# Delta tail: routing order, twenty paired block slots, single tail stores

### Which function is being tuned?

```python
x = x + linear_attention(layernorm(x))      # x: 8 x 512 x 128, 16 heads of 64
x = x + ffn(layernorm(x))
x = x + delta_memory(layernorm(x))          # sequential fast-weight memory, q, k, v, beta from h
x = x + ffn(layernorm(x))

def ffn(h):                                 # 8 experts, the two best of each token
    g = softmax(h @ Wr); top2_w, top2_idx = top_k(g, 2); top2_w = top2_w / sum(top2_w)
    hid = relu(einsum('bsh,ehf->bsef', h, W1)); expert_out = einsum('bsef,efh->bseh', hid, W2)
    return sum(take_along_axis(expert_out, top2_idx) * top2_w)

def delta_memory_step(W, k, v, q, beta):    # in order over the batch axis, 16 heads
    W = W + (beta * (v - W @ k)) outer k
    return W, W @ q
# then @ w_o.T, and layer_norm(h + attn_out, ln_g, ln_b)
```

### What does the change do?

Half-group two is placed ahead of the solving of group three, and half-group four is routed in the last mixing (in the words of the change, "five's", counted from one). Sends are grouped: one half-group at a time between scatters. The bias `ln_b` is added to x by GpSimd. Block and result slots grow from 12 to 20, with one semaphore for two slots; W1 loads are placed eight blocks behind the fetches; filler tails are stored one at a time. In the first stage the loads of x from the third on wait for the RF and W_out blocks.

```diff
-SLOTS, HID_SLOTS, W1_SLOTS, W1_AHEAD = 12, 4, 6, 4
+SLOTS, HID_SLOTS, W1_SLOTS, W1_AHEAD = 20, 4, 6, 4
-A_FULL, A_TAILS = 40, 37
-B_FULL = (24, 40)
+A_FULL, A_TAILS = 40, 31
+B_FULL, B_TAILS = (24, 40), 32
...
# SP, first stage, loads of x
                 if t == 1:
...
+                    wait_apart(sp, weights.blk_in, 64, K.passed)
# GpSimd, first expert layer
-                elif 11 <= j < 11 + 2 * NT:
+                elif j == 10:
                     route_slot(LAST - 1)
-                    router.send_one(pool, LAST - 1, j - 11)
+                    router.send(pool, LAST - 1)
-                elif 20 <= j < 20 + 2 * NT:
+                elif j == 16:
                     route_slot(LAST)
-                    router.send_one(pool, LAST, j - 20)
+                    router.send(pool, LAST)
# VectorE, last body of the first stage: table parts 0 | 1, 2 | 3 move ahead; scale_last(0) ahead of part 3
...
+    def of_pair(self, q, rounds):
+        whole = sum(j % SLOTS // 2 == q for j in range(BLOCKS))
+        return 16 * (self.n_use * whole + min(2 * rounds, whole))
     def fetch(self, sp, j):
...
-        if b >= SLOTS:
-            sp.wait_ge(self.F["y_stored"][u], b // SLOTS * 16)
+        if j >= SLOTS:
+            sp.wait_ge(self.F["y_stored"][u // 2], self.of_pair(u // 2, j // SLOTS))
...
# SP, second expert layer
             for j in range(BLOCKS):
-                if j >= 4:
-                    ffn.load_w1(sp, j)
                 if j == B_FULL[0]:
+                    w1_until(B_FULL[0])
                     wait_apart(sp, block_table.table_ready, 2, K.passed)
                     router.sent_all(sp, (3, 3))
-                elif j == B_FULL[1] - 3:
-                    block_table.store_tails(sp)
                 elif j == B_FULL[1]:
+                    w1_until(B_FULL[1])
...
                 ffn.fetch(sp, j)
+                w1_until(min(max(j - 7, min(j + 1, W1_SLOTS)), W1_LOADED))
+                if 0 <= j - B_TAILS < EXPERTS:
+                    block_table.store_tail(sp, j - B_TAILS)
# GpSimd, delta memory and second expert layer
+            def shift(m):
+                pool.wait_ge(S["h_ready"], m + 1)
+                pool.tensor_tensor(x_group(m), x_group(m), C["ln_b"]..., ALU.add).then_inc(S["shifted"], 1)
...
+            send(2)
+            ln_out.root(pool, C["minus_half"], 2)
             for i in range(2 * NT):
                 if i == NT:
-                    ln_out.root(pool, C["minus_half"], 2)
-                router.send_one(pool, route(2), i)
-            send(3)
-            root(4)
+                    root(4)
+                router.send_one(pool, route(3), i)
             root(5)
+            ln_out.root(pool, C["minus_half"], 3)
+            send(4)
             for j in range(BLOCKS):
                 ffn.scatter(pool, j)
-                if j == 2:
-                    ln_out.root(pool, C["minus_half"], 3)
-                elif j == 8:
+                if j == 3:
                     root(6)
-                elif j == 14:
-                    root(7)
-                for r, first in ((4, 3), (5, 10), (6, 20), (7, 28)):
-                    if first <= j < first + 2 * NT:
-                        router.send_one(pool, route(r), j - first)
+                    for i in range(2 * NT):
+                        if i == NT:
+                            root(7)
+                        router.send_one(pool, route(5), i)
+                elif j == 11:
+                    send(6)
+                elif j == 18:
+                    send(7)
# TensorE: rank(3) after the last values; turn(4), score(4) in the last mixing at p = 5, 6; rank(4) after block 0
-                for r, at in ((5, (4, 5, 9)), (6, (17, 18, 20)), (7, (22, 23, 26))):
+                for r, at in ((5, (2, 3, 7)), (6, (11, 12, 16)), (7, (19, 20, 22))):
# VectorE
             solve(3, 0)
             choose(2)
+            place(2)
             for i in range(1, SOLVE_PARTS):
                 solve(3, i)
-            place(2)
+            choose(3)
             residual(2)
             output_statistics(2)
-            choose(3)
             build(3, 0)
+            place(3)
             build(3, 1)
             output_normalize(2)
...
             route_statistics(4)
+            block_table.part(dve, 0, 0)
+            block_table.part(dve, 0, 1)
             route_normalize(4)
+            block_table.part(dve, 0, 2)
+            block_table.part(dve, 0, 3)
...
+            choose(4)
+            route_statistics(5)
             residual(3)
+            output_statistics(3)
# in the block loop: place(4) at j = 1 (3 before), choose(5) 5 (7), place(5) 8 (10), table 1 at 11 to 16 (12 to 15),
# place(6) 18 (21), place(7) 23 (27), table 2 at 24 to 27 (28 to 31)
```

More of the change, by code:

```diff
@@ L311, in store_unused, with store_tail @@
         sp.dma_start(self.rows[UNUSED:UNUSED + P, :], self.C["filler"][:, :]).then_inc(self.filler_stored, 16)
[L313 to L317, removed]
+    def store_tail(self, sp, e):
+        if e == 0:
+            sp.wait_ge(self.tail_ready, 1)
+        end = sp.value_load(self.C["tail"][0:1, e:e + 1], min_val=e * REGION, max_val=e * REGION + TOKENS)
+        sp.dma_start(self.rows[bass.ds(end, P), :], self.C["filler"][:, :]).then_inc(self.filler_stored, 16)
     def tails_stored(self, sp):
@@ L728, in linear_attention @@
         phiq_flat = phiqT[LAST % 2 - 1][:, :, :].rearrange("p a n -> p (a n)")
[L729 to L732, removed]
         rn_flat = rn_wide[:, :, :].rearrange("p a n -> p (a n)")
-        homes["blk"] = rn_flat[:, 0:F["blk"]]
-        block_table = BlockTable(K, C, "f", rows, rn_flat[:, F["blk"]:F["blk"] + 1280], ((0, A_FULL), (A_FULL, BLOCKS)))
+        o, W = F["w1_now"] + F["blkT"], F["hidT"]
+        wide_y = (phiq_flat.shape[1] - W) // DIM
+        homes = {"w1_now": phik_flat[:, 0:F["w1_now"]], "blkT": phik_flat[:, F["w1_now"]:o], "hidT": phiq_flat[:, 0:W],
+                 "blk": [rn_flat[:, u * ROW:(u + 1) * ROW] for u in range(ExpertLayer.BLOCK_SLOTS)],
+                 "y": [phiq_flat[:, W + u * DIM:W + (u + 1) * DIM] for u in range(wide_y)]
+                 + [phik_flat[:, o + u * DIM:o + (u + 1) * DIM] for u in range(ExpertLayer.BLOCK_SLOTS - wide_y)]}
+        block_table = BlockTable(K, C, "f", rows, rn_flat[:, ExpertLayer.BLOCK_SLOTS * ROW:][:, 0:1280], ((0, A_FULL), (A_FULL, BLOCKS)))
         ffn = ExpertLayer(K, C, ctx, "f", 0, rows, parts, homes, wide_bank[0:2], ring, wide_bank[2:4])
@@ L780, in _ @@
             for j in range(BLOCKS):
-                if j == A_TAILS:
-                    block_table.store_tails(sp)
+                if 0 <= j - A_TAILS < EXPERTS:
+                    block_table.store_tail(sp, j - A_TAILS)
                 if j == A_FULL:
@@ L1098, in body @@
                     router.placed(dve, t - 2)
+                if last:
+                    block_table.part(dve, 0, 0)
                 dve.wait_ge(kv_ready, 3 * t + 3)
@@ L1184 @@
 class ExpertLayer:
-    FLOATS = {"blk": SLOTS * ROW, "blkT": HID_SLOTS * P, "hidT": HID_SLOTS * FC * P, "y": SLOTS * DIM,
-              "w1_now": W1_SLOTS * FF}
+    BLOCK_SLOTS = SLOTS
+    FLOATS = {"blkT": HID_SLOTS * P, "hidT": HID_SLOTS * FC * P, "w1_now": W1_SLOTS * FF}
     def __init__(self, K, C, ctx, tag, n_use, rows, parts, homes, t_bank, hid_bank, y_bank):
         self.K, self.C, self.rows, self.parts = K, C, rows, parts
-        self.first = n_use * BLOCKS
+        self.first, self.n_use = n_use * BLOCKS, n_use
         self.w_in = C["w_in"][n_use]
[L1195 to L1202, removed]
+        self.blk, self.y = homes["blk"], homes["y"]
+        self.blkT = homes["blkT"].rearrange("p (u c) -> p u c", u=HID_SLOTS)
+        self.hidT = homes["hidT"].rearrange("p (u f n) -> p u f n", u=HID_SLOTS, f=FC)
+        self.w1_now = homes["w1_now"].rearrange("p (u c) -> p u c", u=W1_SLOTS)
         self.t_bank, self.hid_bank, self.y_bank = t_bank, hid_bank, y_bank
@@ L1219, in slot @@
     def slot(self, j):
-        b = self.first + j
-        return b, b % SLOTS
+        return self.first + j, j % SLOTS
+    def of_pair(self, q, rounds):
+        whole = sum(j % SLOTS // 2 == q for j in range(BLOCKS))
+        return 16 * (self.n_use * whole + min(2 * rounds, whole))
     def fetch(self, sp, j):
@@ L1228, in fetch @@
         row = sp.value_load(self.C["table"][0:1, 0, j:j + 1], min_val=0, max_val=UNUSED)
-        if b >= SLOTS:
-            sp.wait_ge(self.F["y_stored"][u], b // SLOTS * 16)
-        sp.dma_start(self.blk[:, u, :], self.rows[bass.ds(row, P), :]).then_inc(self.F["blk_in"][u], 16)
+        if j >= SLOTS:
+            sp.wait_ge(self.F["y_stored"][u // 2], self.of_pair(u // 2, j // SLOTS))
+        sp.dma_start(self.blk[u], self.rows[bass.ds(row, P), :]).then_inc(self.F["blk_in"][u // 2], 16)
     def load_w1(self, sp, j):
@@ L1244, in stored @@
     def stored(self, sp):
-        for u in range(SLOTS):
```

(139 more changed lines are left out.)

20 lines of the change are left out of this document (8 added, 12 removed).

### What does the profiler show before the change?

One profiled execution on the slowest core, in us unless ns is written; L12 is line 12 of the kernel. 1 busy time (PEld: TensorE's weight loads), 2 busy tenths in 40 slices (PEclk: granted clock), 3 DMA queues, 4 the chain that ended last, 5 costly groups with the idle time before them and its releaser, 6 DMA issues.

```text
span 1112.6 us, 31824 instructions
## 1 busy us (share of the span) xinstructions
PE 969.7 (87%) x12175; PEld 718.9 (65%) x12175; DVE 556.8 (50%) x1923; ACT 528.2 (47%) x1047; POOL 328.5 (30%) x323
## 2 busy tenths in 40 slices
PE   5999999999899899769889899899981999786991
PEld 4446665566699899734435754684571689786990
DVE  3336355543665322045477387758737548541213
ACT  1453334433145555445655755666660465342550
POOL 1200332223236765300000010033000435775551
PEclk8999999999999999879999999899996999897996
DMA  9533422434022332240111201120125124253216
GB/s 235 163 77 78 98 53 54 90 95 97 28 54 76 90 83 68 64 100 3 37 42 42 79 1 41 24 77 21 41 62 188 42 67 120 88 149 91 71 52 229
DMA packets 83347, 88.01 MB, mean 79 GB/s; under 512 B 11663, under 2 KB 61668, under 8 KB 82688
## 3 DMA queue, kind: packets, MB, share of 16 engines
q1 hardware_dynamic: 71296, 66.16, 23.4%
q0 software_dynamic: 8640, 16.93, 4.7%
q10 hardware_dynamic: 3264, 2.88, 0.8%
HBM read 59.21 MB, written 27.64 MB: 78 GB/s over the span
## 4 chain that ended last, share of the span: by engine, by line
PE 36%; DVE 6%; issue 4%; ACT 4%; DMA 4%; POOL 2%; SPq 2%; POOLq 0%; DVEq 0%; ACTq 0%
PE b_ring L1673 8%; PE b_ring L1279 5%; PE b_ring L1290 5%; PE b_g L1694 4%; PE b_ring L1640 4%; PE b_g L1718 3%; PE b_s L1680 3%; ACT early L1835 2%; PE b_ring L1733 2%; SPq L1495 2%; DMA early<-expert_parts 1%; DVE b_kq L2023 1%; DMA b_coef<-gram_compact 1%; POOL expert_parts L1253 1%; POOL expert_rows L269 1%
## 5 line engine op out<-in xcount | busy, mean ns | idle before, releaser
L1673 PE MATMUL b_ring<-b_hT,b_qkT 128*128 128x512 f32 x256 | 120.8, 614 | 6.7 <-DVE b_kq L2023 6.7
L2023 DVE SCALAR_TENSOR_TENSOR b_kq<-b_exp,b_ring 128x512 f32<-128x512 f32 x128 | 83.7, 684 | 47.5 <-ACT b_exp L1821 45.8
L1253 POOL DMA_INDIRECT expert_parts<-phiqT,a_rn_wide x71 | 75.3, 1060 | 52.0 <-issue 26.4
L269 POOL DMA_INDIRECT expert_rows<-f_route_sent,f_route_place_id x64 | 62.3, 974 | 94.2 <-DVE f_route_place_id L225 50.9
L1821 ACT ACTIVATE b_exp<-b_ring 128x512 f32<-128x512 f32 x128 | 72.9, 605 | 32.6 <-PE b_ring L1673 21.6
L1253 POOL DMA_INDIRECT expert_parts<-b_v,b_hT x71 | 74.7, 1052 | 44.4 <-issue 25.6
L1673 PEld LDWEIGHTS b_ring<-b_hT,b_qkT 128*128 128x128 f32 x256 | 46.6, 192 | 62.0 <-issue 42.3
L269 POOL DMA_INDIRECT expert_rows<-g_route_sent,g_route_place_id x48 | 51.9, 1082 | 111.4 <-DVE g_route_place_id L225 98.6
L1279 PE MATMUL b_ring<-b_v,b_kq 128*128 128x128 f32 x568 | 80.0, 287 | 1.0 <-issue 0.8
L1290 PE MATMUL b_ring<-wide,b_v 128*128 x568 | 78.9, 285 | 0.0
L966 ACT ACTIVATE phik<-a_ring 128x512 f32<-128x512 f32 x64 | 38.2, 597 | 81.4 <-PE a_ring L811 81.4
(11 more groups left out here) (316 smaller groups left out, 1869.4 us busy)
## 6 DMA issues: line engine op xcount, KB each, us to landing
a_rn_wide<-norm_compact SPq DMA_DIRECT2D x28, 512.0 KB, 8.6
wide<-in_L_ffn_W SPq DMA_DIRECT2D x32, 256.0 KB, 5.7
b_kq<-in_L_ffn_W SPq DMA_DIRECT2D x20, 256.0 KB
a_rn_wide<-expert_rows SPq DMA_DIRECT2D x71, 65.0 KB
b_hT<-expert_rows SPq DMA_DIRECT2D x71, 65.0 KB
b_v<-expert_parts SPq DMA_DIRECT2D x8, 512.0 KB, 7.2
gram_compact<-wide SPq DMA_DIRECT2D x64, 64.0 KB
b_coef<-gram_compact SPq DMA_DIRECT2D x4, 1024.0 KB, 4.9
```

Source lines behind the costliest of these rows:

```text
L269: pool.indirect_dma_start(self.rows, bass.IndirectOffsetOnAxis(self.place_id[:, k, n:n + 1], 0), self.sent[:, n, k, :], None).then_inc(sel ...
L1253: pool.indirect_dma_start(self.parts, bass.IndirectOffsetOnAxis(self.blk[:, u, DIM + 1:ROW].bitcast(U32), 0), self.y[:, u, :], None, bound ...
L1673: pe.matmul(ring[n % 4][:, :], w, hT[:, g % 2, half * 512:half * 512 + 512], start=True, stop=True)\
L2023: dve.scalar_tensor_tensor(out=kq[:, p % 2, k // 2, (k % 2) * 512:(k % 2) * 512 + 512], in0=exps[:, n % EXPS, :], scalar=1.0, in1=ring[n % ...
```

### What were the times without the change?

| what | us |
|---|---|
| median of three runs (lowest, highest) | 1111.25 (1107.73, 1119.47) |
| profiled execution, its own time | 1114.34 |
| its span | 1112.6 |
| TensorE / VectorE / ScalarE / GpSimd busy | 969.7 / 556.8 / 528.2 / 328.5 |
| TensorE busy from 838 to 860 us | 0.00 of 22 |
| TensorE busy from 887 to 914 us (last mixing) | 24.91 of 27 |
| TensorE busy from 952 to 965 and 965 to 978 us | 10.35 of 13, 4.90 of 13 |
| TensorE busy from 1001 to 1012 and 1012 to 1023 us | 5.75 of 11, 7.23 of 11 |
| TensorE busy from 1023 to 1086 us | 62.83 of 63 |
| GpSimd busy from 930 to 952 us | 17.58 of 22 |
| wait for rows in the first expert layer, 330 to 470 us | 4.0 |

### What was expected?

Two stretches were taken to carry the change: the delta memory's end, where TensorE waits for VectorE's solving, and the second expert layer, waiting for GpSimd's rows. 1111 - 18 - 12 - 4 - 2 = 1075 us, range 1055 to 1092.

### Faster or slower?

Change in run time: -3.5%.

The changed kernel takes 1074.88 us (median of four runs, 1072.73 to 1077.04). The kernel before takes 1113.7 us beside it; the ratio is 0.9652, with a 95% interval of 0.9591 to 0.9713: about 39 us faster. The span of the profiled execution fell from 1112.6 to 1070.9 us, by 41.7.

| landmark on TensorE, start in us | before | after | ahead by | this step |
|---|---|---|---|---|
| first key features | 31.61 | 22.91 | 8.7 | 8.7 |
| first expert layer, first block's W1 | 314.61 | 300.53 | 14.1 | 5.4 |
| first expert layer, last block's W1 | 456.6 | 436.5 | 20.1 | 6.0 |
| mixing two (the last but one) of the delta memory | 816.61 | 800.76 | 15.9 | -4.2 |
| last mixing of the delta memory | 887.14 | 851.68 | 35.5 | 19.6 |

What follows compares the result with a forecast made beforehand.

Steps and rivals of the forecast that it cites:

- Solving: End of the delta memory: placing half-group two early lets TensorE work beside VectorE's solving; last mixing starts near 869, 18 us gained.
- Start: Kernel's start and the moved table parts of the first stage: together 2 us gained.
- Second expert layer: Blocks 24 and 40 wait less for rows, new W1 waits come at blocks 25 and 31; 172 to 160 us, 12 gained.
- First expert layer: First expert layer, with 20 slots: loses its 4 us wait for rows.
- The other side: W1 loads stall TensorE at bursts of sends, late half-group four rows stop last mixing: 45 us given back, 1120 us.

Runs made afterwards that it cites:

- The four other kernels: The changed kernel with one edit each: x-load wait removed, 1082.69 us; placing of half-group two moved back, 1090.01; W1 behind own fetch, 1059.61; table parts put back, 1078.65.

### Why the total was right, and which of its terms were not

The forecast was 1075 us: 1111 us less 18 at the solving of the delta memory, 12 in the second expert layer, 4 in the first and 2 at the start. The measurement is 1074.88 us. That the two agree so closely is luck. By the distances between landmarks in the traces the terms were 19.6, 7.6, 6.0 and 14.1 us, and 5.5 us that the sum didn't have were lost in the rest of the delta memory. The main cause of the gain of 38.8 us (1113.7 to 1074.88) is the placing of half-group two ahead of the solving: 17.4 us in the traces, and 15.1 by the times.

**Solving: right in mechanism, 18 forecast, 19.6 measured.** The prediction said that TensorE's turn of half-group three waits for the places of half-group two, which VectorE computed only after solving, and that with the places ahead TensorE works beside the solving. So it was. TensorE had stood still for 23.7 us; now the rest of mixing two and the last values ran in that time. From the start of mixing two to the last mixing it took 50.9 us instead of 70.5. With that one line put back it took 68.3 us, and the kernel 1090.01 instead of 1074.88; the other 2.2 us belong to moves that weren't separated. Placing was taken as free in VectorE's idle time, and nearly was. It needs an exponent from ScalarE, which stood there behind eight activations of 5.13 us in sum, so that placing began only after 7.90 us of waiting, at 818.25. The solving waited for its coefficients nearly as long: it began 5.3 us after their load was issued, and 5.0 us with the line put back.

**The rest of the delta memory: put at nothing, 5.5 lost.** From the end of the first expert layer to mixing two the changed kernel took 364.3 us and the kernel before 360.0. The four other kernels, which differ from the changed one in no line that runs there, took 360.6 to 364.4, so part of this at least is spread between executions, or all. No run tried it, and the cause stays open. The last mixing took 29.1 us instead of 27.8: it now holds 1.0 us of scoring half-group four, and its first 128 products, behind a wait of 3.8 us instead of 0.7, took 3.2 us instead of 2.1.

**Start: the failed step.** The prediction gave the kernel's start and the moved table parts 2 us together; they gave 14.1, a third of the gain. The loads of x, held back until the RF and W_out blocks (weights that TensorE multiplies first) are in, no longer share the DMA engines with them: the W_out blocks landed in 8.2 us instead of 12.4, TensorE's wait for the four blocks fell from 8.7 to 1.8 us, the products behind it took 3.8 us instead of 6.0 at a granted clock of 1.00 instead of 0.62, and the features began 8.7 us sooner. With only this wait removed, the features began at 32.1 us again, and the kernel took 1082.69 us. I hadn't looked at what TensorE waited for in the first 30 us. The Trainium skill, "DMA: Bandwidth & Descriptors", section "Issuing engines are not separate DMA queues", says that DMAs of all issuing engines end up on the same 16 DMA engines and interleave; the trace agrees, since the W_out blocks on ScalarE's queue landed 4.2 us sooner when only SyncE's queue was held back. The table parts are worth 4.1 us in the traces. With them alone put back, VectorE's scaling of the last queries stood behind them: TensorE waited for it 3.46 us instead of 0.71, and the two products behind that wait took 10.2 us instead of 8.8, at a granted clock of 0.83 instead of 1.00. The times of that run (1078.65 us) don't resolve so little.

**Second expert layer: the waits right, their worth not; 12 forecast, 7.6 measured.** The prediction counted 17 fewer indirect DMAs ahead of block 40, "25 us or more", against a new wait of 18 us for the W1 weights of block 25 and 6 us at block 31. Seventeen at 1.27 us are 21.6 us, TensorE idled for only 20.6 us in the whole layer, and the parts named would leave 1 us and not 12. The waits went and came as forecast. Those of 4.5, 5.3 and 3.9 us for the rows of blocks 24, 37 and 40 were gone (block 37's had stood behind eight tail stores, which the prediction didn't mention; spreading these out was not tried alone), so were two of 2.7 and 4.0 us at routing steps, and waits of 12.4, 2.2 and 2.4 us for W1 blocks came. TensorE's idle time in the layer was 20.7 us in the end, as much as before; the 7.6 us came from its busy time, 142.4 us instead of 150.1. One microsecond of that is the scoring of half-group four, which moved into the last mixing; the rest went with a mean granted clock of 0.96 instead of 0.92 (the same 568 W1 products took 76.7 us instead of 80.0).

The W1 block of block 25 was issued at 947.73 us, behind fetches 32 and 33. Both wait for scatter 13 (one semaphore serves two slots), which was issued at 941.71, behind half-group six's sends. TensorE went on at 950.32, which is 69.6 us after the layer's start, where 65 was forecast; the missing 4.6 us are mostly the queue's own issuing, 3.6 us from fetch 32 to this load, with a tail store in between, which the sum left out. The wait was 12.4 us and not 18, because TensorE came to block 25 only 57.2 us after the layer's start and not 47 after it: it was busy for 53.4 us of these, with routing steps beside the blocks, and idle for 3.8. With W1 loaded right behind its own fetch all three waits were gone, the layer took 153.4 us instead of 163.1, and the kernel 1059.61 us. So the queue's order, and not the rate of the scatters, was what held TensorE there. The Trainium skill, "DMA: Bandwidth & Descriptors", section "Anatomy of one DMA — SWDGE (gpsimd) path", says that DMA engines don't wait on semaphores and that any such wait happens on the issuing sequencer; that bears out here, since a load whose own slot was free stood behind a fetch that waited for a scatter.

**First expert layer: 4 forecast, 6.0 measured.** The 4.0 us wait for rows of the kernel before is gone from the trace. The rest is the clock: TensorE's busy time fell from 138.0 to 136.0 us, and the one stretch of the kernel before with a granted clock below 1.00 was that around the wait (0.91 from 380 to 400 us). How much of it is the 20 slots and how much the grouped sends was not separated.

**The other side** that was feared had two halves. The stalls of the W1 loads behind the paired slots came, 17.0 us of them, where the sum had them already; no wait for half-group four showed in the last mixing, which took 1.3 us longer for the reasons above.

### What carries over to other kernels?

Before a change is forecast, look at the idle time of the busiest engine in every stretch that the diff touches, its smallest line too: one wait on a queue was worth 8.7 us here, more than the whole reworked layer. Work that is moved into an engine's idle time is free only if its inputs are there by then; follow them back into the programs of the other engines. Here they came 7.9 us late, still inside the idle time, and cost 0.3 us. Count idle and busy time apart: the second expert layer got 7.6 us shorter with the same idle time. It had waits of 12.4, 2.2 and 2.4 us in place of five of 2.7 to 5.3, and a mean granted clock of 0.96 in place of 0.92. And when more slots let one kind of load run further ahead in an in-order queue, check what other loads stand behind it: the W1 loads eight places behind the deep fetches cost 9.6 us of the layer.

### What did the runs show of the hardware?

- The queue of SyncE needed 1.1 to 1.3 us for each transfer whose address it reads from a table (944.17, 945.28, 946.53, 947.73), though an issue itself shows 0.34 to 0.36 us. Three in a row take nearly as long as two blocks of TensorE (3.8 us).
- After the 12.4 us wait TensorE's granted clock was 0.50 of full speed from 950 to 954 us, the 1.2 GHz level, and one block's W2 product took 1.71 us instead of 0.89; from 954 to 960 it was 0.94. Block 25 took 3.96 us (950.32 to 954.28) instead of 1.90, so this wait cost 2 us more than its length. The windows of the changed kernel:

```profile
938.00:950.00 12.00, 0.00 (x0) 0.00 (x0) 7.48 (x27) 0.37 (x2) 9.26 (x10) 0.63 0.30 93
950.00:954.00 4.00, 3.68 (x17) 3.71 (x18) 0.00 (x0) 0.60 (x1) 3.09 (x4) 0.50 0.50 121
954.00:960.00 6.00, 6.00 (x52) 6.00 (x51) 0.85 (x2) 3.37 (x9) 4.48 (x6) 0.94 0.53 140
```
